# The second of two layer norms takes its factor from the first one's variance

**Trace summary.** The page is one execution under the profiler, slowest core; times in us unless marked ns, Lnnn a source line. Parts: engine busy times, 40 slices in busy tenths (PEclk is TensorE's granted clock), DMA queues, the critical chain, the costliest instruction groups (busy, mean ns, idle before and its releaser), DMA issues. The chain is left out here.

```text
span 1428.2 us, 28647 instructions
## 1 busy us (share of the span) xinstructions
PE 1088.4 (76%) x8805; PEld 1026.7 (72%) x8806; DVE 772.0 (54%) x2080; ACT 568.8 (40%) x1413; POOL 332.8 (23%) x280
## 2 busy tenths in 40 slices
PE   0002679999899899799989999716967878778693
PEld 0001569899799799799879988716967868778693
DVE  1979654665565456455456554235455554545542
ACT  0504325335244253343434433224635446455462
POOL 2464100030110101101101011113244342433421
PEclk9995789999899899999999999757989889898897
DMA  7420110010100101101001010055445336153324
GB/s 208 149 68 0 45 45 1 23 37 2 39 11 27 39 1 38 39 1 38 10 30 37 2 30 23 19 170 140 98 91 151 90 87 158 30 151 90 87 45 112
DMA packets 67290, 87.94 MB, mean 62 GB/s; under 512 B 8992, under 2 KB 58450, under 8 KB 66839
## 3 DMA queue, kind: packets, MB, share of 16 engines
q1 hardware_dynamic: 41074, 54.88, 12.6%
q0 software_dynamic: 26112, 31.71, 10.7%
HBM read 63.87 MB, written 26.67 MB: 63 GB/s over the span
## 5 line engine op out<-in xcount | busy, mean ns | idle before, releaser
L1892 DVE TENSOR_TENSOR gTl<-g,gTh 128x256 fp32r<-128x256 f32 x224 | 160.5, 721 | 170.1 <-ACT gTh L1754 162.9
L835 PE MATMUL bank<-oh_k,oh_a 128*128 128x125 f16 x1250 | 190.6, 290 | 63.1 <-DVE oh_k L1191 43.9
L196 PE MATMUL bank<-hTh,w_ihh 128*128 128x250 f32 (+1 forms) x624 | 190.4, 305 | 4.8 <-DVE hTl L1427 4.7
L713 ACT ACTIVATE counts<-bank 128x250 f16<-128x250 f32 (+3 forms) x325 | 122.0, 377 | 167.3 <-PE bank L835 164.4
L1191 DVE TENSOR_TENSOR oh_a<-iota_rep,a_tab 128x512 f16<-128x512 f16 (+1 forms) x325 | 142.5, 439 | 74.4 <-PE bank L835 57.2
L196 PE MATMUL bank<-w2h,gTh 128*128 128x256 f32 x448 | 133.3, 297 | 64.7 <-DVE gTl L1892 64.7
L835 PEld LDWEIGHTS bank<-oh_k,oh_a 128*128 128x128 f16 x1250 | 115.9, 119 | 90.8 <-DVE oh_k L1191 40.5
L647 POOL DMA_INDIRECT rows_d<-rows,posu x50 | 65.3, 1305 | 485.8 <-DVE posu L1405 428.8
L197 PE MATMUL bank<-hTl,w_ihh 128*128 128x250 f32 (+1 forms) x624 | 175.7, 282 | 0.0
L198 PE MATMUL bank<-hTh,w_ihl 128*128 128x250 f32 (+1 forms) x624 | 175.3, 281 | 0.0
L844 PE MATMUL bank<-counts,xn 128*128 128x250 f16 (+2 forms) x1300 | 173.0, 279 | 3.0 <-issue 2.7
(11 more groups left out here) (234 smaller groups left out, 2347.2 us busy)
## 6 DMA issues: line engine op xcount, KB each, us to landing
raw_e<-in_L_ffn_W SPq DMA_DIRECT2D x32, 512.0 KB, 6.8
x_blk<-rows_d SPq DMA_DIRECT2D x29, 260.0 KB, 2.8
w1h<-in_L_ffn_W POOLq DMA_DIRECT2D x7, 1024.0 KB, 6.4
w2h<-in_L_ffn_W POOLq DMA_DIRECT2D x7, 1024.0 KB, 9.3
out<-acc_d SPq DMA_DIRECT2D x1, 3125.0 KB, 12.0
raw<-in_L_gnn_W_ih SPq DMA_DIRECT2D x6, 512.0 KB, 3.6
xn_row<-xn_d SPq DMA_DIRECT2D x12, 250.0 KB
x_row<-in_x SPq DMA_DIRECT2D x12, 250.0 KB
```

The lines of the kernel that those rows point to most:

```text
L196: nc.tensor.matmul(out, lh, rh, start=start, stop=False)
L713: a_.activation(to, of, ACT.Copy).then_inc(cnt_taken, 1)
L835: ins = t_.matmul(ps_cnt[r % 2][:, u * KEYS:(u + 1) * KEYS], a[:, :, u * HALVES + h], k[:, :, u * HALVES + h], start=(h == 0), stop=(h == ...
L1892: v_.tensor_tensor(gT[1][:, m, :], g32[:, m % 2, :], gT[0][:, m, :], ALU.subtract).then_inc(gl_ready, 1)
```

**Timings so far.**

| what | before |
|---|---|
| median of 3 runs | 1427.27 us (1426.03 to 1429.35) |
| span of the profiled execution | 1428.2 us |
| PE busy | 1088.4 us (76%) |
| DVE busy | 772.0 us (54%) |
| ACT busy | 568.8 us (40%) |
| POOL busy | 332.8 us (23%), 280 instructions |
| PE waited for DVE's one-hot tables (`bank` L835 from `oh_k` L1191), 210 to 930 us | 19.9 us in 9 waits |
| PE busy between 423.00 and 437.30 us, one stage's first part | 14.01 of 14.30 us |
| PE busy between 446.00 and 477.00 us, the same stage's last part | 29.83 of 31.00 us |

**Task.**

```python
def _layernorm(x, axis=-1, eps=1e-05):
    m = jnp.mean(x, axis=axis, keepdims=True)
    v = jnp.var(x, axis=axis, keepdims=True)
    return (x - m) / jnp.sqrt(v + eps)

def _L0_ffn_ref(x, Wr, br, ln_g, ln_b, W1, b1, W2, b2):
    ...
    logits = xt @ Wr + br                       # router, top 2 of 8
    ...
    mu = xt.mean(axis=-1, keepdims=True)
    var = ((xt - mu) ** 2).mean(axis=-1, keepdims=True)
    xn = (xt - mu) * jax.lax.rsqrt(var + LN_EPS)
    ...                                         # experts work on xn
x = x + _L0_gnn_ref(xn, edge_index, ...) + _L0_mix_ref(xn[None], ...)[0]
x = x + _L0_ffn_ref(_layernorm(x, axis=-1)[None], ...)[0]
```

**Patch.** DVE no longer measures the moments of t_row. After the first factor, POOL works out the second from it in three more instructions (square, multiply and add, power); the second add of eps goes. DVE's application of the second factor no longer subtracts a mean, and it stands in a function of its own, which a stage calls after the first part of the cell (`cell_out(0)`) instead of ahead of the first late one-hot tables. For the last tile it stands where it stood.

```diff
@@ route (POOL)
-                for turn in range(2):
-                    pool.wait_ge(var_ready, 2 * r + turn + 1)
-                    pool.sem_inc(pool_apart, 1)
-                    st.did(g_.tensor_scalar(rs2[:, 0, 0:tiles], mv2[:, 0:tiles, 1], LN_EPS, None,
-                                            ALU.add))
-                    st.settle()
-                    g_.tensor_tensor(rs2[:, 1, 0:tiles], rs2[:, 0, 0:tiles],
-                                     half_pow[0:TILE, 0, 0:tiles], ALU.pow).then_inc(rs_ready, 1)
+                inv, again, work = (rs2[:, q, 0:tiles] for q in range(3))
+                pool.wait_ge(var_ready, r + 1)
+                pool.sem_inc(pool_apart, 1)
+                st.did(g_.tensor_scalar(work, mv2[:, 0:tiles, 1], LN_EPS, None, ALU.add))
+                st.settle()
+                g_.tensor_tensor(inv, work, half_pow[0:TILE, 0, 0:tiles], ALU.pow).then_inc(
+                    rs_ready, 1)
+                pool.wait_ge(rs_ready, 2 * r + 1)
+                pool.sem_inc(pool_apart, 1)
+                st.did(g_.tensor_tensor(work, inv, inv, ALU.mult))
+                st.settle()
+                st.did(g_.tensor_scalar(work, work, -LN_EPS, 1.0 + LN_EPS, ALU.mult, ALU.add))
+                st.settle()
+                g_.tensor_tensor(again, work, half_pow[0:TILE, 0, 0:tiles], ALU.pow).then_inc(
+                    rs_ready, 1)
@@ normalise (DVE)
-                moments(lambda u: x2[:, parity, u, :], 0)
...
                 for u in range(tiles):
                     ins = v_.tensor_scalar(t_row[:, u, :], x2[:, parity, u, :], mv2[:, u, 0:1],
-                                           rs2[:, 1, u:u + 1], ALU.subtract, ALU.mult)
+                                           rs2[:, 0, u:u + 1], ALU.subtract, ALU.mult)
                 ins.then_inc(t_ready, 1)
+
+            def normalise_again(r, tiles, st):
                 dve.wait_ge(t_ready, r + 1)
-                moments(lambda u: t_row[:, u, :], 1)
-
+                dve.wait_ge(rs_ready, 2 * r + 2)
                 dve.wait_ge(scattered, r * (32 * TPG) + 16)
                 for u in range(tiles):
-                    st.did(v_.tensor_scalar(rows[:, u, 0:DIM], t_row[:, u, :], mv2[:, u, 0:1],
-                                            rs2[:, 1, u:u + 1], ALU.subtract, ALU.mult))
+                    st.did(v_.tensor_scalar(rows[:, u, 0:DIM], t_row[:, u, :],
+                                            rs2[:, 1, u:u + 1], None, ALU.mult))
@@ stage (DVE)
                 cell_out(0)
+                if s.routes:
+                    normalise_again(r, TPG, st)
                 cell_out(1)
@@ after the last stage (DVE)
             normalise(GROUPS - 1, 0, end.tiles, st)
+            normalise_again(GROUPS - 1, end.tiles, st)
             choose(end, GROUPS - 1, end.tiles, st)
```

More of the change, by code:

```diff
@@ L294, in gnn_phase @@
         mv2 = m.sbuf("mv2", [TILE, TPG, 2], F32)
-        rs2 = m.sbuf("rs2", [TILE, 2, TPG], F32)
+        rs2 = m.sbuf("rs2", [TILE, 3, TPG], F32)
         lg = m.sbuf("lg", [TILE, TPG, EXPERTS], F32)
@@ L1327, in normalise @@
             def normalise(r, parity, tiles, st):
[L1328 to L1338, removed]
-                moments(lambda u: x2[:, parity, u, :], 0)
+                for u in range(tiles):
+                    ins = v_.bn_stats(bn2[:, u, :], x2[:, parity, u, :])
+                st.did(ins)
+                st.settle()
+                for u in range(tiles):
+                    ins = v_.bn_aggr(mv2[:, u, :], bn2[:, u, :])
+                ins.then_inc(var_ready, 1)
+                dve.wait_ge(var_ready, r + 1)
+                dve.wait_ge(rs_ready, 2 * r + 1)
                 for u in range(tiles):
                     ins = v_.tensor_scalar(t_row[:, u, :], x2[:, parity, u, :], mv2[:, u, 0:1],
-                                           rs2[:, 1, u:u + 1], ALU.subtract, ALU.mult)
+                                           rs2[:, 0, u:u + 1], ALU.subtract, ALU.mult)
                 ins.then_inc(t_ready, 1)
+            def normalise_again(r, tiles, st):
                 dve.wait_ge(t_ready, r + 1)
-                moments(lambda u: t_row[:, u, :], 1)
+                dve.wait_ge(rs_ready, 2 * r + 2)
                 dve.wait_ge(scattered, r * (32 * TPG) + 16)
                 for u in range(tiles):
-                    st.did(v_.tensor_scalar(rows[:, u, 0:DIM], t_row[:, u, :], mv2[:, u, 0:1],
-                                            rs2[:, 1, u:u + 1], ALU.subtract, ALU.mult))
+                    st.did(v_.tensor_scalar(rows[:, u, 0:DIM], t_row[:, u, :],
+                                            rs2[:, 1, u:u + 1], None, ALU.mult))
             def choose(s, r, tiles, st):
```

**Outcome.** Change in run time: +0.22%.

The change made the kernel slower by a quarter of a per cent: 1431.01 us (median of 20 runs, 1426.54 to 1434.82) against 1427.6 us (20 runs, 1423.46 to 1429.85), ratio 1.0022, 95% interval 1.0012 to 1.0032. The forecast was 1426.8 us within 1421.5 to 1431.0 and put 0.17 on slower by over 0.2%. The profiled executions alone hardly differ (1429.35 and 1430.19 us).

What follows compares the result with a forecast made beforehand. PE was taken to bound the kernel, so DVE's freed time becomes waiting; only 0.1 us is won after the last stage: 1427.3 - 0.1, about 1427 us. It predicted 1426.8 us, range 1421.5 to 1431 us.

Steps and rivals of the forecast that it cites:

- the 2.7 us which VectorE saves per stage: In each routing stage, DVE's second measurement and wait for POOL go: 3.4 us, of which 0.73 us comes back later.
- a longer wait for ScalarE: Ahead of aggl, the next thing DVE owes PE: DVE already waited 0.23 us for ACT, so freed time is absorbed there.
- a wait of 1.11 us for TensorE: At the last of four late one-hot tables behind the moved application: DVE's wait for PE, said to absorb its 0.73 us.
- about 1 us sooner: After the last stage: second norm's factor comes earlier, but logits end at 927.73, old application at 927.78; at most 0.1 us won.
- the sum: Whole kernel: 1427.3 less 0.1 us, about 1427 us, the freed DVE time otherwise absorbed.
- half a microsecond in each of five turns: At the loop's turns, where PE waits 2.67 us for late one-hot tables: shifted stalls either way, 2.5 us in all.
- strongest way to slower: In ten loop stages: one-hot tables of later PE builds pushed past their turn, 0.7 us each, ending at 1434 us.
- the 32 us: Over the twelve stages that route: DVE time freed by the change, 2.7 us a stage.

**Why the prediction was wrong.**

The main cause of the loss: the change takes 14 instructions out of VectorE's loop body (420 to 406), and with that the loop's jump back falls at another place against the fetches of VectorE's code, which come as packets of 8,192 bytes, one every 128 instructions. VectorE's idle time after the jump went from 18.3 to 25.2 us in four jumps, a second one shortly behind it from 14.8 to 12.1 us, net 4.2 us. The one-hot tables that VectorE makes for TensorE's matmuls come later by that, and the graph phase took 3.7 us more in the profiled executions; the whole kernel took 3.4 us more by the medians. With 14 do-nothing instructions put back and all else of the change kept the kernel took 1426.44 us; with 24 do-nothing instructions added to the loop of the kernel before the change it took 1431.64 us.

- The prediction said that the stages are bound by TensorE and that the 2.7 us which VectorE saves per stage would turn into a longer wait for ScalarE. Right: that wait went from 0.23 to 3.56 us in the stage read, and the stages that don't follow a jump kept their length within 0.4 us.
- It said that VectorE's application of the second factor at its new place, 0.73 us, would be absorbed by a wait of 1.11 us for TensorE. It was absorbed, but not by that wait: that one is still 1.10 us after, and with the application put back at its old place the kernel stayed slow, at 1430.37 us. What absorbed most of it, 0.61 us long at its new place, was an earlier wait of 0.40 us in the same group of tables: they start 0.52 us later behind the cell part than before, and the last of them starts 4.04 us behind it instead of 4.03.
- It said that after the last stage the second factor would come about 1 us sooner and at most 0.1 us would be won. The first is too much: the second application starts 1.80 us behind t_row instead of 2.38, 0.6 us sooner. The second is right: from t_row to the logits' add it is 2.78 us before (924.99 to 927.77) and 2.79 us after; VectorE now waits 0.63 us for the logits.
- The step that failed is the sum, 1427.3 less 0.1 us: it puts what the shorter loop body does to the standstills at the loop's turn at nothing. The prediction had seen such a standstill (TensorE waiting 2.67 us) and that a shorter body could shift it either way, and used that, at half a microsecond in each of five turns, only for how far the time could move. The loop jumps back four times. At each jump the idle time ahead of VectorE's first instruction grew by 1.7 us (6.9 in four) and the second one shrank by 0.7 (2.7 in four), so 1.0 us net: twice the size that was allowed for, towards slower. The kernel measured 1431.01 us, 0.01 us beyond the range.
- Its strongest way to slower, tables pushed past their turn by 0.7 us in each of ten loop stages by the moved application or by shifted standstills, 1434 us in all, named the standstills but not where they act. Only the four stages behind a jump grew, by 0.3 to 1.3 us each, and the moved application has no part in it.
- That something was at stake there could have been asked of the trace: the standstills are 33 us of VectorE's idle time in four jumps (18.3 and 14.8), as much as the 32 us that the prediction had VectorE freed by, and TensorE waits in them. The diff's one effect on them, the number of instructions in the body, can be counted. The direction itself could hardly be read off one trace, though: of the distances tried between the last fetch boundary, where a packet of 128 instructions begins, and the jump (6, 20, 44, 66 and 126 instructions) only 20 gave the short wait, and that is the one which the kernel before happened to have.

What stays open is why the wait is short at that one distance. The fetch of the loop's head begins 2.0 to 2.6 us after the jump where the last fetch began 2.0 to 2.3 us ahead of it, and 3.8 to 4.3 us after it where the last one began 0.4, 8.7, 13, 20 or 29 us ahead. That a fetch just begun holds up the head's was the first theory. It does not explain the long wait: with the loop's code placed 120 instructions further on there was no fetch in the 28 us ahead of three of the four jumps, and the waits were as long (6.1 to 6.4 us of idle time). Whether the time since the last fetch decides, or the place within the fetched block, was not told apart.

**What to carry to other kernels.**

In a kernel whose trace shows packets on the instruction queues again at every jump back of a loop, count the instructions of every loop body that a change makes longer or shorter, on every engine, and look in the trace for idle time put down to issue behind the jump back: here 14 instructions, whatever they did, weighed more than 2.7 us of work saved off the critical path in each stage. A change that frees an engine which is off the critical path gains little by itself, so its side effects decide. Before such a change is thrown away or kept by a quarter of a per cent, time it once more with do-nothing instructions up to the old length, and once with its code placed elsewhere: here the placement alone was worth 11 us, and at the old length the change was worth nothing that could be measured (ratio 0.9995, 0.998 to 1.001).

**What the runs showed of the hardware.**

- A jump back to code that has to be fetched cost VectorE 4.2 to 6.5 us of idle time, and 2.9 to 4.2 us more at the next fetch boundary, where the next packet of code begins, if that stood 16 instructions behind the loop's head. With it 24 instructions behind, the second wait was 2.2 us in all four turns together.
- Fetches on queue q14 were of 8,192 bytes and repeated every 128 instructions of VectorE's code, which fits 64 bytes for each; "Vector Engine (DVE) Microarchitecture Reference" of the Trainium skill, section "Instruction fetch and dispatch (NX sequencer)", gives that width, and the trace agrees.
- In the stages that follow a jump, in which TensorE has waited for tables, its mean granted clock was 0.91 to 0.94 of 2.4 GHz, and 1.00 in the stages read that follow none; the clock record has half of full speed, 1.2 GHz, for part of such a stage. In the kernel before the change, four matmuls on the counts took 1.01 us right behind that wait (at 483.89 us) and 0.61 us at 495.45 us.
- 60 semaphore increments in the loop body, on an engine that waits for others, left the time unchanged within what could be measured (1430.71 against 1431.01 us, both with the long wait at the jump).
